# Evicting the transposed rows one step ahead in a causal attention, and splitting expert weights in both loops of a mixture of experts

### Which function is being tuned?

```python
def _L0_xattn_ref(q, k, v, ...):               # q: 8 batches x 256 x 256, one head
    qp = q @ Wq.T + bq; kp = k @ Wk.T + bk; vp = v @ Wv.T + bv
    scores = einsum('bhqd,bhkd->bhqk', qp, kp) / sqrt(D), causal mask
    return (softmax(scores) @ vp) @ Wff.T + bff

def _L0_ffn_ref(x, ...):                       # E = 8 experts, top 2, capacity 640 rows
    for e in range(E):
        x_e = x_flat[idx]                      # the rows that expert e keeps
        y_e = gelu(x_e @ W1[e] + b1[e]) @ W2[e] + b2[e]
        y_flat = y_flat.at[idx].add(y_e * w[:, None])
    ...                                        # rows over capacity take a fallback network

x = x + tanh(g_xattn[0]) * _L0_xattn_ref(_layernorm(x), ctx_1024, ctx_1024, ...)
x = x + tanh(g_ffn[0]) * _L0_ffn_ref(_layernorm(x), ...)
... (the second attention and the second mixture)
```

### What was edited?

In the first attention the copy of ps_x into xT for batch n + 1 is issued in step n, after the copy of the folded v product and ahead of the row normalisation and the two exponentials. In the capacity experts the split weights have one buffer instead of two; W2 of expert e is split in the first loop of expert e itself, and W1 of expert e + 1 in the second loop of expert e. Each matrix has its own semaphores and its own load, issued once the split of the expert before it is done. The diff, cut to its core (VectorE's low halves follow ScalarE's high halves piece by piece):

```diff
+            def turned(n, u):
+                after(act, s_ptx, n)
+                after(act, s_ps, n, 2)
+                act.activation(xT[u][:], halves(ps_x), ACT.Copy).then_inc(s_xT, 1)
+
+            turned(0, 0)
+
             def step(n, u, front, back, gate):
                 m, v, g = n - 1, 1 - u, n - 2
                 if front:
-                    after(act, s_ptx, n)
-                    after(act, s_ps, n, 2)
-                    act.activation(xT[u][:], halves(ps_x), ACT.Copy).then_inc(s_xT, 1)
                     after(act, s_pq, n)
...
                     act.activation(vp[u][:], halves(ps_w), ACT.Copy).then_inc(s_vp, 1)
+                    if has_next(n):
+                        turned(n + 1, v)
                 if back:
...
-        w1h = [sb(f"w1h{u}", [P, C, F], F16) for u in range(2)]
+        w1h = sb("w1h", [P, C, F], F16)
...
             def step(e, u, slots, rows, products):
-                if rows and not (isinstance(e, int) and e + 2 >= E):
-                    sp.wait_ge(s_wl, (e + 2) * 2 * WP)
-                    load(e + 2)
+                if products and rows:
+                    sp.wait_ge(s_wl2, (e + 1) * WP)
+                    load_down(e + 1)
+                if rows and slots:
+                    sp.wait_ge(s_wl1, (e + 2) * WP)
+                    load_up(e + 2)
...
                         act.activation(hh[:, f, :], h[f % 2][:].rearrange("p a b -> p (a b)"), ACT.Copy)\
                             .then_inc(s_hh, 1)
-                    if rows and f < len(split):
-                        if f == 0:
-                            act.wait_ge(s_w, (e + 2) * 32)
-                            count(act, s_py, e * CT)
-                        stage, high, low = split[f]
-                        act.activation(high, stage, ACT.Copy, scale=WS).then_inc(s_wh, 1)
+                        if f < WP:
+                            if f == 0:
+                                act.wait_ge(s_w2, (e + 1) * 16)
+                            act.activation(down[f][1], down[f][0], ACT.Copy, scale=WS).then_inc(s_wh2, 1)
...
-                if products:
-                    for j in range(CT):
+                for j in range(CT):
+                    if rows and j < WP:
+                        if j == 0:
+                            act.wait_ge(s_w1, (e + 2) * 16)
+                            count(act, s_ph, (e + 1) * FC)
+                        act.activation(up[j][1], up[j][0], ACT.Copy, scale=WS).then_inc(s_wh1, 1)
+                    if products:
                         act.wait_ge(s_yb, e * CT + j + 1)
...
                 if products:
                     pe.wait_ge(s_xl, (e + 1) * CT)
-                    pe.wait_ge(s_wl, (e + 1) * 2 * WP)
+                    pe.wait_ge(s_wl1, (e + 1) * WP)
...
+                        if j == 0:
+                            pe.wait_ge(s_wl2, (e + 1) * WP)
```

More of the change, by code:

```diff
@@ L747, in experts_capacity @@
         w2 = sb("w2", [P, FC, D])
-        w1h = [sb(f"w1h{u}", [P, C, F], F16) for u in range(2)]
-        w1l = [sb(f"w1l{u}", [P, C, F], F16) for u in range(2)]
-        w2h = [sb(f"w2h{u}", [P, FC, D], F16) for u in range(2)]
-        w2l = [sb(f"w2l{u}", [P, FC, D], F16) for u in range(2)]
+        w1h = sb("w1h", [P, C, F], F16)
+        w1l = sb("w1l", [P, C, F], F16)
+        w2h = sb("w2h", [P, FC, D], F16)
+        w2l = sb("w2l", [P, FC, D], F16)
         h = [sb(f"h{k}", [P, 2, HALF]) for k in range(2)]
@@ L770, in experts_capacity @@
         s_emg = sem("emg"); s_gi = sem("gi"); s_ems = sem("ems"); s_jmp = sem("jmp"); s_si = sem("si")
-        s_g = [sem("g0"), sem("g1")]; s_w = sem("w"); s_gate = sem("gate"); s_b1 = sem("b1")
-        s_px = sem("px"); s_xh = sem("xh"); s_xl = sem("xl"); s_wh = sem("wh"); s_wl = sem("wl")
+        s_g = [sem("g0"), sem("g1")]; s_w1 = sem("w1"); s_w2 = sem("w2"); s_gate = sem("gate"); s_b1 = sem("b1")
+        s_px = sem("px"); s_xh = sem("xh"); s_xl = sem("xl"); s_wh1 = sem("wh1"); s_wl1 = sem("wl1")
+        s_wh2 = sem("wh2"); s_wl2 = sem("wl2")
         s_ph = sem("ph"); s_h = sem("h"); s_hh = sem("hh"); s_hl = sem("hl")
@@ L797, in experts_capacity, with pieces @@
         WP = 4
[L799 to L806, removed]
+        def pieces(*tiles):
+            flat = [t[:].rearrange("p a b -> p (a b)") for t in tiles]
+            n = flat[0].shape[1] // WP
+            return [[f[:, k * n:(k + 1) * n] for f in flat] for k in range(WP)]
+        up, down = pieces(w1, w1h, w1l), pieces(w2, w2h, w2l)
+        assert WP <= CT and WP <= FC
         block = ctx.enter_context(nc.Block())
@@ L813, in _, with load_up, load_down @@
             sp.dma_start(b2[:], ins["L0_ffn_b2"].partition_broadcast(P)).then_inc(s_ldb, 16)
[L815 to L819, removed]
-            def step(e, u, slots, rows, products):
-                if rows and not (isinstance(e, int) and e + 2 >= E):
-                    sp.wait_ge(s_wl, (e + 2) * 2 * WP)
-                    load(e + 2)
+            def load_up(e):
+                sp.dma_start(w1[:], ins["L0_ffn_W1"][e].rearrange("(c p) f -> p c f", p=P)).then_inc(s_w1, 16)
+            def load_down(e):
+                sp.dma_start(w2[:], ins["L0_ffn_W2"][e].rearrange("(c p) d -> p c d", p=P)).then_inc(s_w2, 16)
+            load_up(0)
+            load_down(0)
+            def step(e, u, slots, rows, products):
+                if products and rows:
[4 more added lines that the diff above has]
+                    load_up(e + 2)
                 if isinstance(e, int) and e == -1:
@@ L920, in step @@
                 v = 1 - u
-                split = pieces((w1, w2), (w1h[v], w2h[v]), (w1l[v], w2l[v])) if rows else []
                 if products:
@@ L1027, in step @@
                                           ALU.subtract).then_inc(s_hl, 1)
[L1028 to L1032, removed]
+                        if f < WP:
+                            dve.wait_ge(s_wh2, e * WP + f + 1)
+                            dve.scalar_tensor_tensor(out=down[f][2], in0=down[f][0], scalar=WS, in1=down[f][1],
+                                                     op0=ALU.mult, op1=ALU.subtract).then_inc(s_wl2, 1)
                     if rows and 0 <= f - FIRST < CT:
@@ L1063, in step @@
                                              op0=ALU.add, op1=ALU.add).then_inc(s_si, 1)
-                    for j in range(CT):
+                for j in range(CT):
+                    if rows and j < WP:
+                        dve.wait_ge(s_wh1, (e + 1) * WP + j + 1)
+                        dve.scalar_tensor_tensor(out=up[j][2], in0=up[j][0], scalar=WS, in1=up[j][1], op0=ALU.mult,
+                                                 op1=ALU.subtract).then_inc(s_wl1, 1)
+                    if products:
                         dve.wait_ge(s_py, e * CT + j + 1)
@@ L1117, in step @@
                         for c in range(C):
-                            hi, lo = w1h[u][:, c, f * P:(f + 1) * P], w1l[u][:, c, f * P:(f + 1) * P]
+                            hi, lo = w1h[:, c, f * P:(f + 1) * P], w1l[:, c, f * P:(f + 1) * P]
                             for k, (a, b) in enumerate(((hi, xh[u]), (hi, xl[u]), (lo, xh[u]))):
@@ L1152, in step @@
                             hi, lo = hh[:, f, j * P:(j + 1) * P], hl[:, f, j * P:(j + 1) * P]
-                            for k, (a, b) in enumerate(((hi, w2h[u]), (hi, w2l[u]), (lo, w2h[u]))):
+                            for k, (a, b) in enumerate(((hi, w2h), (hi, w2l), (lo, w2h))):
                                 last = pe.matmul(ps_y[(j + CT) % 2][:, 0:D], a, b[:, f, :], start=(f == 0 and k == 0),
```

### What did one profiled run look like?

How to read it: one execution, slowest core, us unless ns; L and a number is a source line. 1 busy time by engine, 2 the same in 40 slices (tenths; PEclk the granted TensorE clock), 3 DMA queues, 4 the chain that set the end, 5 groups by cost and what they waited for, 6 DMA issues and landing times. The chain is left out here.

```text
span 981.1 us, 15352 instructions
## 1 busy us (share of the span) xinstructions
PE 670.2 (68%) x4856; PEld 494.8 (50%) x4856; DVE 519.2 (53%) x1701; ACT 428.3 (44%) x847; POOL 333.3 (34%) x473
## 2 busy tenths in 40 slices
PE   3878887215599989998923487877778411576765
PEld 3766776113477766776722244545545310354544
DVE  1354453271755476545302567778764368656551
ACT  1333323003565577556511265565656210455562
POOL 1323332115165334644222153444443110342422
PEclk9997898556799999999975697898878655687887
DMA  5132131225255424541221122222201030344431
GB/s 166 45 112 71 64 109 44 77 94 161 52 138 141 120 66 94 140 129 17 25 46 38 39 79 67 77 75 76 67 24 39 27 112 0 114 121 111 122 85 22
DMA packets 74955, 78.66 MB, mean 80 GB/s; under 512 B 8101, under 2 KB 66513, under 8 KB 74641
## 3 DMA queue, kind: packets, MB, share of 16 engines
q1 hardware_dynamic: 62305, 62.11, 19.8%
q0 software_dynamic: 10928, 15.57, 9.3%
q10 hardware_dynamic: 1664, 0.27, 0.2%
HBM read 54.99 MB, written 22.94 MB: 79 GB/s over the span
## 5 line engine op out<-in xcount | busy, mean ns | idle before, releaser
L1630 DVE CUSTOM_DVE_ANT_0 c_sn<-c_ps_s,k_mask 128x128 f32<-128x128 f32 (+1 forms) x256 | 75.8, 352 | 55.9 <-PE c_ps_s L1768 55.8
L1154 PE MATMUL b_ps_y<-b_w2h,b_hh 128*128 128x256 f16 x320 | 88.9, 278 | 10.1 <-DVE b_xl L1036 9.9
L1154 PE MATMUL b_ps_y<-b_w2h,b_hl 128*128 128x256 f16 x320 | 88.8, 277 | 0.0
L1154 PE MATMUL b_ps_y<-b_w2l,b_hh 128*128 128x256 f16 x320 | 88.7, 277 | 0.0
L910 POOL DMA_INDIRECT res<-b_y,b_s_idx x40 | 71.5, 1787 | 45.6 <-ACT b_y L950 36.0
L896 POOL DMA_INDIRECT b_xg<-rows,b_g_idx x40 | 39.9, 997 | 135.3 <-DVE b_g_idx L1054 125.5
L1462 POOL TENSOR_SCALAR_AFFINE_SELECT c_pr<-c_pr 128x512 f32<-128x512 f32 x64 | 43.2, 676 | 112.7 <-ACT c_pr L1521 111.7
L1026 DVE TENSOR_TENSOR b_hl<-b_h,b_hh 128x640 f16<-128x640 f32 x64 | 52.8, 825 | 35.9 <-ACT b_hh L933 35.7
L1796 PE MATMUL c_ps_v<-c_pr,k_vx 128*64 128x256 f32 (+1 forms) x512 | 64.2, 378 | 5.6 <-POOL c_pr L1462 5.0
L1121 PE MATMUL b_ps_h<-b_xh,b_w1h 128*128 128x320 f16 x256 | 57.5, 307 | 13.0 <-ACT b_h L928 12.2
L1521 ACT ACTIVATE c_pr<-c_ps_t 128x768 f32<-128x768 f32 x64 | 51.7, 807 | 16.0 <-PE c_ps_t L1782 16.0
(11 more groups left out here) (382 smaller groups left out, 1819.3 us busy)
## 6 DMA issues: line engine op xcount, KB each, us to landing
b_w<-in_L_ffn_W_dram SPq DMA_DIRECT2D x16, 1024.0 KB, 7.7
d_w<-in_L_ffn_W_up_dram SPq DMA_DIRECT2D x8, 682.0 KB
d_w<-in_L_ffn_W_down_dram SPq DMA_DIRECT2D x8, 640.0 KB
k_ks<-kT SPq DMA_DIRECT2D x48, 64.0 KB, 2.7
c_qs<-q SPq DMA_DIRECT2D x48, 64.0 KB, 2.3
rows<-a_rows SPq DMA_DIRECT2D x8, 264.0 KB, 2.3
rows<-c_rows SPq DMA_DIRECT2D x8, 264.0 KB, 2.2
a_x_in<-in_x_dram SPq DMA_DIRECT2D x8, 256.0 KB, 2.9
```

Of the source, the lines that this page charges most:

```text
L1154: last = pe.matmul(ps_y[(j + CT) % 2][:, 0:D], a, b[:, f, :], start=(f == 0 and k == 0), stop=(f == FC - 1 and k == 2))
L1630: dve.tensor_tensor_reduce(sn[r][:, a:b], ps_s[:, r, a:b], mask[:, a:b], -1.0, 3.0e38, ALU.add, ALU.min, mx[g % 2][:, q, r, j:j + 1]).then ...
```

### What were the times without the change?

| what | value |
| --- | --- |
| time, median of 3 | 988.31 us (987.16 to 988.34) |
| the profiled execution's own time | 982.83 us |
| its span in the profile | 981.1 us |
| mean granted TensorE clock | 0.819 |
| TensorE matmul busy | 670.2 us (68%) |
| VectorE busy | 519.2 us (53%) |
| ScalarE busy | 428.3 us (44%) |
| GpSimd busy | 333.3 us (34%) |

### What was expected?

The prediction took a TensorE-ScalarE chain to bound the first attention and ScalarE the experts' first loop. Terms of 20 us wait, 6 us clock and 12.5 us experts summed to 38 us, so 950 us, between 941 and 963.

### What happened to the run time?

Change in run time: -5.0%.

| | before | after |
| --- | --- | --- |
| time, median of 4 runs | 987.73 us | 938.5 us |
| the profiled execution's own time | 982.83 us | 939.1 us |
| its span in the profile | 981.1 us | 937.4 us |
| mean granted TensorE clock | 0.819 | 0.833 |
| TensorE matmul busy | 670.2 us | 654.0 us |

The ratio is 0.9501, with a 95% interval of 0.9464 to 0.9538: about 49 us faster, where 38 us was forecast. 938.5 us lies 2.5 us outside the forecast's range, at the fast end. The two profiled executions differ by only 43.7 us, since that of before was one of the quicker ones and that of after had a slower set-up.

The account below looks back on a forecast made before the run.

Parts of the forecast that it names:

- The limit in the attention: First attention: TensorE idles 3.56 us for ScalarE's late copy; some six of seven hand-overs give 3.3 us, 20 us.
- The price of the clock: First attention, product behind the gap: TensorE restarts at its lower clock, counted 1 us a hand-over, 6 us.
- the clock stays up for whole steps: First attention: TensorE's clock stays up through whole steps, which would give 941 us.
- The risk of shortened steps meeting another wait: First attention: clock stays low, steps meet load of x or normalisation chain; half the attention's part comes, 963 us.
- The experts: Capacity experts: four of eight weight pieces leave ScalarE's first loop, 2.1 us for each of seven experts; net 12.5 us.
- The last expert: Capacity experts: the last expert, which split nothing, now splits four pieces, costing 2 us back.
- The first expert's late W1 split: Capacity experts: W1 split now comes after the first expert's rows, hidden by VectorE's longer stand for GpSimd's fills.
- The way to a slower kernel: Experts: late single-buffer W1 load stalls ScalarE, some 5 us per expert; attention's gain also lost, about 1000 us.
- The sum: Whole kernel: 20 us wait, 6 us clock and 12.5 us experts make 38 us, so 950 us.

### Why the prediction missed, and what the runs showed in its place

**What made the kernel faster.** The earlier copy in the first attention gives 33.7 us when it is the only change (951.39 us against 985.07 us), and the weight splits over both loops give 13.1 us when they are (972.0 us). About two thirds of the attention's part (21.6 us of 33.6 us in the traces) is TensorE's wait for ScalarE. The rest, 12 us, is TensorE's clock: in six of the seven waits between batches it fell to the lower level, and the products behind the wait ran slowly.

**The limit in the attention: right.** The forecast said that TensorE waits for a copy that ScalarE issues only after a normalisation and two exponentials, and that ScalarE is free at the moment when the copy could be made. In the trace the wait fell from 23.7 us to 2.1 us over eight batches, and ScalarE still idles both ahead of the copy and ahead of the normalisation. The term was put at 20 us and measured 21.6 us.

**The price of the clock: the step that failed.** The forecast counted 1 us a hand-over, 6 us, for TensorE restarting at its lower clock. It was 12 us, 2 us a hand-over. The rows already held more: q's product alone took 3.78 us against 1.89 us for an equal one at the full clock, 1.9 us. That difference was seen and then halved, with no row that said why. In every second hand-over the transposes and k's product behind it were slow too. These rows of the kernel before are TensorE's behind q's product, first in such a hand-over (wait 3.56 us), then in the next one (wait 3.39 us), where both are back at their full-clock durations:

```profile
78.44 1.06 PE L541 MATMUL a_ps_x<-ident,a_rows 128*128 128x128 f32 x4
79.29 2.52 PE L549 MATMUL a_ps_k<-a_cT,a_wkT 128*128 128x256 f32 x8
...
97.66 0.60 PE L541 MATMUL a_ps_x<-ident,a_rows 128*128 128x128 f32 x4
98.10 1.89 PE L549 MATMUL a_ps_k<-a_cT,a_wkT 128*128 128x256 f32 x8
```

The forecast did name the case that the clock stays up for whole steps, but only as its fast end, 941 us, and not in its sum; that case came. In the trace of the full change the granted clock between the first and the last copy is 1.00 where it was 0.90, and TensorE's busy time for the same products is 10.4 us less. The direct test leaves the copy late and fills the wait with products whose result is thrown away: q's product falls from 3.78 us to 1.99 us and the kernel is 12.4 us faster (974.9 us against 987.27 us, ratio 0.9867, 0.9822 to 0.9912). The Trainium skill, in TensorE: Matmul & The Clock Gate, under What's actually happening, says that "the default state is throttled, and activity releases the throttle" and gives 1.2 and 2.4 GHz as the two states; the trace agrees, with 3.78 us against 1.89 us for equal groups of eight matrix instructions.

**The risk of shortened steps meeting another wait: did not come.** The slow end of the forecast, 963 us, was the case that the load of x or the normalisation chain would limit the shorter batches and only half of the attention's part would come. TensorE is busy 88.14 us of the 90.40 us between the first and the last copy, so it was itself the next limit.

**The experts: the mechanism right, the sum in part by luck.** The forecast moved half of the weight splits out of the first loop, where ScalarE is the limit, for 12.5 us net. 13.1 us was measured alone, and 13.75 us lies between the stage's first matmul and its last gated output in the two traces. The make-up differs. Each expert's first loop lost the 2.1 us of ScalarE's time, but its period only 1.63 us, as the first output comes 0.45 us later after it. With 1.5 us in the first expert, six periods and 0.9 us back in the last, that is 10.4 us. The other 3.3 us the forecast did not have: two experts gained 3.3 us each, 1.7 us more than the others, since their stretches had also run at a lower granted clock before (0.95 for 33 us), where a stretch of after that covers an expert has 1.00. In the five traces with the experts as before, one to three experts are 1.7 us longer in this way, and in the two traces with the changed experts none is.

```profile
312.00:345.00 33.00, 30.34 (x241) 22.80 (x240) 18.80 (x38) 20.04 (x35) 14.58 (x12) 0.95 0.45 105
444.00:477.00 33.00, 30.08 (x230) 23.02 (x228) 15.05 (x31) 19.64 (x34) 12.28 (x19) 0.95 0.22 25
```

```profile
308.00:338.00 30.00, 28.66 (x249) 23.18 (x247) 19.30 (x38) 20.15 (x36) 16.12 (x11) 1.00 0.49 120
```

The first two rows are the kernel before, the third the kernel after; after the stretch and its length stand the busy times of the engines, and the granted clock is the third figure from the right. What made those stretches run slower was not tested. The last expert, which now splits four pieces of its own, costs 0.9 us and not the 2 us forecast (26.54 us before, 27.41 us after). The first expert's late W1 split was expected to hide behind GpSimd's fills, and it does: TensorE waits 3.42 us for it, yet VectorE's wait for the fills shrinks from 16.52 us to 14.38 us. The two rows are of the kernel after:

```profile
204.20 0.71 PE L1139 MATMUL b_ps_h<-b_xh,b_w1h 128*128 128x320 f16 x2 [3.42 <-DVE b_w1l L1081]
...
218.52 0.15 DVE L1095 TENSOR_SCALAR k_mod_i<-k_lane_i 128x1 int32<-128x1 int32 x1 [14.38 <-POOL k_vx L884]
```

**The way to a slower kernel: did not come.** A single W1 buffer whose load starts late would have stalled ScalarE ahead of the outputs. In the trace of after ScalarE never waits for a load before any of the 32 pieces of W1 or the 32 pieces of W2.

**The sum.** With 12 us for the clock the forecast's own terms give 44.5 us and about 944 us, inside the range of 941 to 963 us. Measured was 938.5 us. Of the 5 us between them the wait gave 1.6 us more and the experts 0.6 us; the rest is as large as the spread of the kernel before, whose median was 987.73 us beside the full change and 985.07 us beside the single parts. The two parts measured alone make 46.8 us, and the full change 49.2 us (its interval is 46 to 53 us).

### What carries over to other kernels?

Where TensorE waits in every step of a pipeline, price the wait twice: the idle time, and the excess of the products behind it over equal products later in the same step, summed until one runs at its full-clock duration. Read it from more than one step: here the two kinds of hand-over give about 3.0 and 1.8 us, 14 us over six as an estimate, where 12 us was measured. Look for the copy that frees TensorE and put it in the in-order engine's program at the first point where its input exists, ahead of work whose inputs come later. In this kernel shortening the wait from 3.4 to 3.6 us to 2.5 to 2.7 us left about three quarters of the clock's price, closing it to 0.25 us removed it. Work of a saturated engine that is needed only a loop later belongs in the loop where that engine idles, and 0.45 us of 2.1 us per expert is what the next limit kept.

### What did the runs show of the hardware that was not expected?

Filling an idle stretch of TensorE with products whose result is thrown away made the kernel 12.4 us faster. Filling it in all eight batches, and 2.6 us too long in six of them, made it slower by 9 to 11 us although the clock stayed at 1.00.

The length of the wait did not settle what the clock did. With the copy put between the normalisation and the exponentials, each of six waits of 2.50 to 2.67 us was followed by a product at the lower clock (3.40 to 3.58 us against 1.99 us). In the kernel before, a wait of 2.59 us was not: q's product behind it took 1.99 us, and the granted clock of that step (40.69 to 55.89) was 1.00.

```profile
41.32 1.99 PE L549 MATMUL a_ps_q<-a_xT,a_mqk 128*128 128x256 f32 x8 [2.59 <-ACT a_xT L373]
```

The kernel with only the experts changed has the same wait of 2.59 us at the same hand-over, and there the product took 3.46 us. What decides between the two was not tested.

A float32 product with a moving operand of 128 by 256 is two matrix instructions in the trace: 14 products show as x28 and took 6.21 us.
